# Products of the identity with itself on TensorE during the first six half strips

### Which function is being tuned?

```python
x = x + relu(A_norm @ layernorm(x) @ W)      # A_norm[i, j] = adj[i, j] / sqrt(rowsum[i] * rowsum[j])
xf = layernorm(x)
idx = argmax(xf @ router_w.T + router_b)     # one of 32 experts for each row
h = relu(xf @ W1[idx] + b1[idx])
x = x + relu(h @ W2[idx] + b2[idx])          # x: 8192 x 128, adj: 8192 x 8192, all float32
```

### What was edited?

In TensorE's stream, ahead of each of the first six half strips, a function goes through chunks 3, 2 and 1 of that half strip. For each row group that ScalarE sums there, it waits until the group is summed and then multiplies the identity with itself four times into bank `pz[1]`, which nothing else uses in this pass and whose content isn't read. ScalarE sums 5, 5 and 7 groups of these chunks in the first four half strips, and 5, 5 and 8 in the next two.

```diff
@@ -901,8 +901,22 @@
                                            start=(q == 0), stop=(q == QS - 1))
                 ins.then_inc(sums_full, 1)
 
+
+            BUSY_HALVES, BUSY = 6, 4
+
+            def keep_busy(s, u):
+
+                for q in range(QS - 1, 0, -1):
+                    n = chunks1.index((s, u, q))
+                    for v in range(act_upto[n] - act_groups[n], act_upto[n]):
+                        pe.wait_ge(raw_by_act, v + 1)
+                        for _ in range(BUSY):
+                            nc.tensor.matmul(pz[1][:, 0:P], ident[:, :], ident[:, :], start=True, stop=True)
+
             i = 0
             for s, u in halves:
+                if 2 * s + u < BUSY_HALVES:
+                    keep_busy(s, u)
                 for k in range(len(left[s, u])):
                     if k == max(0, len(left[s, u]) - LATE):
                         sum_quads(s, u)
```

### What does the profiler show before the change?

The page is one execution under the profiler, slowest core; times in us unless marked ns, Lnnn a source line. Parts: engine busy times, 40 slices in busy tenths (PEclk is TensorE's granted clock), DMA queues, the critical chain, the costliest instruction groups (busy, mean ns, idle before and its releaser), DMA issues.

```text
span 1230.2 us, 14916 instructions
## 1 busy us (share of the span) xinstructions
PE 1101.8 (90%) x4918; PEld 834.0 (68%) x4918; DVE 712.2 (58%) x1164; ACT 687.9 (56%) x2220; POOL 159.2 (13%) x206
## 2 busy tenths in 40 slices
PE   0336588999999999999999999999999979999996
PEld 0225476888888888888888888755555535567555
DVE  4676767786778686675867665153344373333325
ACT  6788888898978786787877676111011102223222
POOL 1000000000000000000000000222100047512475
PEclk9966878999999999999999999999999999999999
DMA  9999999999999898787978776499888849669924
GB/s 378 427 430 428 426 413 417 388 422 376 407 409 347 329 372 324 312 316 293 347 289 314 263 306 231 152 380 342 311 274 276 269 138 345 224 203 294 314 91 155
DMA packets 74094, 391.52 MB, mean 318 GB/s; under 512 B 9288, under 2 KB 29984, under 8 KB 57632
## 3 DMA queue, kind: packets, MB, share of 16 engines
q1 hardware_dynamic: 55680, 358.94, 76.2%
q0 software_dynamic: 9536, 27.32, 6.5%
q10 hardware_dynamic: 8800, 4.30, 1.2%
HBM read 372.70 MB, written 17.83 MB: 317 GB/s over the span
## 4 chain that ended last, share of the span: by engine, by line
PE 71%; DMA 12%; ACT 11%; DVE 4%; issue 2%; SPq 1%; DVEq 0%; ACTq 0%
PE bank L873 37%; PE bank L888 20%; DMA raw<-in_adj 12%; ACT discard L560 9%; PE bank L1027 2%; PE bank L1011 2%; PE bank L900 2%; PE bank L996 2%; PE bank L985 2%; PE bank L926 1%; PE bank L940 1%; PE bank L975 1%; DVE prod L680 1%; PE bank L934 1%; DMA turned<-in_adj_t 1%
## 5 line engine op out<-in xcount | busy, mean ns | idle before, releaser
L560 ACT ACTIVATE discard<-raw 128x512 bf16<-128x512 f32 x920 | 564.6, 616 | 32.7 <-DMA raw<-in_adj 31.9
L873 PE MATMUL bank<-turned,g 128*128 128x256 f32 x2120 | 490.6, 388 | 9.8 <-DVE turned L680 9.4
L873 PEld LDWEIGHTS bank<-turned,g 128*128 128x128 f32 x2120 | 409.9, 195 | 68.5 <-DVE turned L680 11.0
L680 DVE STREAM_TRANSPOSE turned<-raw 128x1024 f32<-128x1024 f32 x265 | 308.1, 1211 | 40.3 <-DMA raw<-in_adj 36.0
L888 PE MATMUL bank<-turned,g 128*128 128x512 f32 x608 | 279.6, 603 | 8.0 <-DMA turned<-in_adj_t 7.3
L888 PEld LDWEIGHTS bank<-turned,g 128*128 128x128 f32 x608 | 110.4, 192 | 122.0 <-issue 111.8
L560 ACT ACTIVATION_READ_ACCUMULATOR discard<-raw 128x1 f32 x920 | 172.6, 188 | 0.0
L449 POOL DMA_DIRECT2D xs<-in_x x32 | 17.6, 551 | 863.5 <-DVE g L688 706.2
L873 PE MATMUL bank<-prod,g 128*128 128x256 f32 x464 | 112.4, 386 | 2.5 <-DVE prod L680 2.5
L873 PEld LDWEIGHTS bank<-prod,g 128*128 128x128 f32 x464 | 89.1, 193 | 16.3 <-DVE prod L680 4.1
L900 PE MATMUL bank<-part,quads 128*128 128x8 f32 x256 | 37.4, 273 | 68.7 <-ACT discard L560 68.6
(11 more groups left out here) (121 smaller groups left out, 705.1 us busy)
## 6 DMA issues: line engine op xcount, KB each, us to landing
raw<-in_adj SPq DMA_DIRECT2D x128, 2048.0 KB, 9.8
turned<-in_adj_t SPq DMA_DIRECT2D x152, 512.0 KB, 5.1
xs<-in_x POOLq DMA_DIRECT2D x32, 256.0 KB, 5.7
raw<-in_pack SPq DMA_DIRECT2D x80, 80.5 KB, 3.1
y_rows<-raw POOLq DMA_DIRECT2D x20, 256.0 KB, 7.1
z_rows<-raw POOLq DMA_DIRECT2D x20, 256.0 KB, 4.6
raw<-y_rows ACTq DMA_DIRECT2D x16, 256.0 KB, 3.9
out<-prod SPq DMA_DIRECT2D x12, 256.0 KB, 3.0
```

Of the source, the lines that this page charges most:

```text
L560: nc.scalar.activation(discard[:, k % 2, :], raw[:, n % RAW, i, :], ACT.Copy, accum_out=part[:, s % 2, u, i, q:q + 1])\
L680: nc.vector.transpose(dst, src[:, :, :, p[2] % TQ, :]).then_inc(piece_turned, 1)
L873: ins = nc.tensor.matmul(bank[:, HROWS * u:HROWS * u + HROWS], g[:, t, b, :], slot(p)[:, b, :], start=(b == groups[0] and i in opens), sto ...
```

### What were the times without the change?

| | us |
|---|---|
| median of 3 runs | 1233.41 |
| lowest, highest | 1231.63, 1233.94 |
| the profiled execution | 1232.0 |
| its span | 1230.2 |
| PE busy | 1101.8 |
| DVE busy | 712.2 |
| ACT busy | 687.9 |

### Faster or slower?

New time over old: 1.0079, so slower.

The changed kernel takes 1243.09 us (median of 4 runs, 1242.47 to 1245.17) against 1233.68 us of the kernel before beside it: ratio 1.0079, 95% interval 1.006 to 1.0098. It is slower by 9.4 us. The profiled execution has a span of 1240.9 us.

The account below looks back on a forecast made before the run. The raw matrix's stream was taken as the limit, about 20 us per half strip. Products make the sixth closing sum about 10 us late, 4 to 5 hidden, about 6 us lost: 1239 us, between 1231 and 1256.

Parts of the forecast that it names:

- The main cause: In the first six half strips, added products ahead of TensorE's closing sums make the sixth about 10 us late; slower 0.66.
- the kernel's own products: On TensorE behind the previous closing sum: 12 instructions in 2.75 us, so 0.9 to 4.3 us for the own column.
- the wait for the scaled rows: On TensorE behind the previous closing sum: about 2.5 us until the scaled rows are there, an estimate.
- The low clock costs nothing there: From 62 to 92 us, TensorE's granted clock of 0.61 costs nothing, as the raw matrix's stream hides the closing sums.
- The stream that is lost isn't made good within its stage: In the raw matrix's stage, about 6 us of stream is lost, and the stream sets the end of this stage.
- The price of the products: On TensorE, four products take 0.89 us at the full clock, so a half strip gets about 15 to 16 us.
- The periods: TensorE's time per half strip: 19.4 us for the second, 21 third and fourth, 24 and 25 fifth and sixth, against 20.
- The start: At the first half strip, a half-clock start would add to the loss of about 6 us; no size given.
- The lateness that is hidden: Where ScalarE waits for closing sums before freeing buffers, some 4 to 5 us of lateness is hidden from the stream.
- The end: After the raw matrix's stage, whose end the stream sets, TensorE is the limit at full clock; about 6 us lost.
- the strongest way to the other side: Warm clock outlasts the sixth half strip: 16 instructions at 209.02 us take 3.4, not 6.43 us; 1230 us; faster 0.09.

### Why was the prediction right, and which of its terms were wrong?

**The main cause, as predicted.** TensorE's closing sum of a half strip (`sum_quads`, which adds up that half strip's partial sums) stands behind the added products. With these, the kernel's own products, the sum itself and the wait for the scaled rows, TensorE needs more than the 20 us in which the stream brings a half strip: 24.75 us from the fifth closing sum to the sixth. The sums fall behind the stream (the sixth starts at 145.81 us instead of 131.49), ScalarE waits for them (25.5 us from 20 to 165 us against 8.4), the raw buffers in which the matrix lands are freed late, and the DMA engines run dry: 63.87 MB moved in the first 165 us against 68.94. That the raw buffers are the way is shown for the first hole in the stream: with ScalarE's root, which waits for the sum, taken after all row groups of the next chunk instead of after the first, the four products left no hole there (427 GB/s from 31 to 62 us, not 377); for the later ones it is read from the traces. With three products per group instead of four the sums are 1.8 us late at the seventh half strip and the kernel takes 1233.90 us, with five they are 36.3 us late and it takes 1269.18. The time follows the lateness and not the number of products: at the tenth closing sum the traces are 0.0, 9.2 and 34.7 us late with three, four and five products, and the kernels 0.2, 9.4 and 35.5 us slower.

**The low clock costs nothing there: right.** With three products per group the granted clock was 0.98 from 62 to 92 us instead of 0.61, and the time was that of the kernel before. The Trainium skill, "TensorE: Matmul & The Clock Gate", section "What's actually happening", states that the idle array runs at 1.2 GHz and the busy one at 2.4. The traces agree from about 60 us on: 0.61 in the stretch with 9.80 of 30 us busy, 0.98 in the one with 27.02. Ahead of that the granted clock of the kernel before can't be taken at its word: the profile has 0.98 from 31 to 62 us, with TensorE busy for 10.14 of 31 us, though its closing sums at 30.63 and 50.47 us took 1.88 and 1.87 us, as long as the one at 71.25 us at a granted clock of 0.50. So added products do buy a warm clock; what it is worth only the stage's limit tells.

**The stream that is lost isn't made good within its stage: right.** Ending the products after four half strips left 5.8 us of lateness at the seventh closing sum and 4.8 us at the end. The stream ran at 428 GB/s from 31 to 62 us before and at 430 from 154 to 185 us after the change; there is no faster rate in which to catch up. The Trainium skill, "Perfetto Trace Analysis", section "Roofline", gives about 435 GB/s as the aggregate of a single core's 16 DMA engines; the trace's 428 to 430 agree.

**The price of the products: right. The periods: right to a microsecond, in part by luck.** The prediction took 0.89 us for four products, so 15 to 16 us for a half strip, and periods from one closing sum to the next of 19.4, 21, 21, 24 and 25 us. The trace has 15.35 and 16.24 us, and 18.55, 21.95, 20.40, 23.01 and 24.75 us. But the terms behind the periods were off and made up for each other. The wait for the scaled rows, put at 2.5 us, was 1.44 us in the first two of these periods, and the trace shows none in the other three; the kernel's own products, put at 0.9 to 4.3 us, took 7.85 us in the last one (121.88 to 129.73 us). And the 25 us don't come out of the prediction's own terms: 0.9 us of the sum, 2.5 of wait, 4.3 and 16 of products make 23.7.

**The start: missed.** The prediction put the sixth sum about 10 us late, with the first on time and a half-clock start as no more than an addition. TensorE's first instruction waits for the load of a constant until about 19 us in both kernels (18.87 us before, 19.25 after); before, it idled there and lost nothing. With products behind that wait, the first closing sum is 6.5 us late (37.15 against 30.63), and the sixth 14.3. About 2.4 of the 6.5 us are a slow start: the first 136 instructions of added products took 17.78 us, the next 136 took 15.35. With the constants' transposes, and the wait for their loads, put behind part of the first half strip's products, these began at 11.30 us, the first sum was on time and the sixth came at 141.43 us, 9.9 us late, as the prediction had it, though its first period was 22.40 us and not 19.4. That kernel took 1240.82 us, not clearly less than the 1243.09.

**The lateness that is hidden: mis-sized.** Predicted was that 4 to 5 us of the sums' lateness don't reach the stream; by the seventh sum 3.1 of 14.3 us were hidden (11.2 us lost), and 3.1 of 9.9 with the products begun at 11.30 us. With the late start and this, the loss of stream was 11.2 us and not 6.

**The end: right in kind.** TensorE was expected to carry the loss to the end. About 2 us are given back: from the ninth closing sum to the tenth it takes 20.87 us after (203.60 to 224.47) and 22.94 before (192.35 to 215.29). Within that interval, TensorE's timeline of the kernel after has

```profile
219.49 5.15 PE L873 MATMUL bank<-turned,g 128*128 128x256 f32 x16 [3.50 <-DVE turned L680]
```

where the kernel before took 6.43 us behind an idle time of 4.29. That resembles the strongest way to the other side that the prediction named (those 16 instructions in 3.4 us at a warmer clock, which would have hidden the whole lateness), at a part of its size. But with products that ended after the fourth half strip, at 98 us, the interval was 20.46 us as well, so a clock kept warm by the products isn't what the runs show; what gives these 2 us back stays open. They are also why 1.8 us of lateness at the seventh sum cost nothing with three products. Behind the tenth sum nothing more comes back: with products in the first four half strips alone the lateness there is 4.5 us, and that kernel is 4.8 us slower than the kernel before.

So 1239 us were forecast and 1243.09 measured, with two errors of the same sign in the lateness and one of the other sign, the 2 us given back.

### What carries over to other kernels?

Filler work on an engine is free only as long as that engine, with its own work and its waits, stays within the period of the stage's limit; beyond this, the lateness adds up from period to period, and a stream that already runs at its full rate gives none of it back (here 3.1 us were hidden by the buffers and about 2 given back in a later stage). So add up the engine's period by stage, from its first possible start (here a constant's load at 19 us). Whether filler behind the work that another engine waits for would be free was not tried here. Before paying for a faster clock, look at what ends last in that stage: here it was the stream, and the clock was worth nothing that could be measured.

### What did the runs show of the hardware that was not expected?

With the products begun early, TensorE was idle for 1.17 us ahead of the first closing sum and for 2.26 us behind it, and came back slower: four instructions took 2.07 us and the next 136 took 17.37, where the changed kernel, behind one idle time of 1.44 us, took 1.13 and 15.35. The granted clock was 0.53 from 33 to 37 us and 0.70 from 37 to 42 us there. And ScalarE's root taken later, with no product added, made the kernel faster by 4 us (1229.74 against 1233.69 us); in the first seven half strips its closing sums stand where they stood (the seventh at 151.92 against 151.77 us), so the gain lies later. About half of it can be seen as idle time of TensorE: from 277 to 600 us it was without a gap with the later root, where it had been idle for 1.9 us in the kernel before. Why, and where the rest lies, stays open.
